# Contexts of six head pairs: one 129-column product for the high probabilities, parts joined on GpSimd

**Trace summary.** One profiled execution on the slowest core, in us unless ns is written; L12 is line 12 of the kernel. 1 busy time (PEld: TensorE's weight loads), 2 busy tenths in 40 slices (PEclk: granted clock), 3 DMA queues, 4 the chain that ended last, 5 costly groups with the idle time before them and its releaser, 6 DMA issues.

```text
span 233.5 us, 8464 instructions; the slowest of 8 cores (231.5 to 233.5 us)
## 1 busy us (share of the span) xinstructions
PE 225.3 (97%) x3046; PEld 167.7 (72%) x3046; DVE 175.1 (75%) x316; ACT 146.8 (63%) x223; POOL 174.1 (75%) x140
## 2 busy tenths in 40 slices
PE   6988889999999999999999999999999999999995
PEld 6922456566666756666675667689999989899995
DVE  2879659778888788888888889974768758856433
ACT  3276575676576666766857667466636467676771
POOL 5479789997667878496784968896993776976662
PEclk9999999999999999999999999999999999999999
DMA  4965744525507333560610350000000000000000
GB/s 123 257 200 139 169 106 114 182 70 136 182 3 173 90 128 70 135 180 6 163 42 1 75 135 3 0 3 3 3 3 3 4 3 3 0 3 28 3 3 22
DMA packets 11063, 17.32 MB, mean 74 GB/s; under 512 B 2040, under 2 KB 6160, under 8 KB 11024
## 3 DMA queue, kind: packets, MB, share of 16 engines
q1 hardware_dynamic: 10896, 16.77, 27.4%
q10 hardware_dynamic: 128, 0.02, 0.1%
HBM read 7.06 MB, written 0.26 MB: 31 GB/s over the span
## 4 chain that ended last, share of the span: by engine, by line
PE 87%; DVE 4%; SPq 2%; issue 2%; DMA 2%; ACT 1%; DVEq 0%; POOL 0%; POOLq 0%; ACTq 0%
PE psum L557 12%; PE psum L553 12%; PE psum L519 10%; PE psum L596 7%; PE psum L594 7%; PE psum L598 7%; PE psum L495 4%; PE psum L767 2%; PE psum L769 2%; PE psum L744 2%; PE psum L768 2%; PE psum L740 2%; PE psum L741 2%; PE psum L481 2%; PE psum L532 2%
## 5 line engine op out<-in xcount | busy, mean ns | idle before, releaser
L1053 POOL TENSOR_TENSOR probs_lo<-probs 128x1024 f16<-128x1024 f32 x48 | 97.0, 2032 | 31.1 <-ACT probs L899 30.1
L1139 DVE TENSOR_REDUCE mcol<-psum 128x1 f32<-128x1024 f32 x64 | 77.4, 1220 | 11.6 <-PE psum L519 11.3
L899 ACT ACTIVATE probs<-psum 128x1024 f32<-128x1024 f32 x64 | 65.5, 1025 | 31.0 <-PE psum L553 27.3
L594 PE MATMUL psum<-v_ext,probs 128*128 128x65 f16 x512 | 53.7, 193 | 0.0
L596 PE MATMUL psum<-v_ext,probs 128*128 128x64 f16 x512 | 53.7, 195 | 0.0
L598 PE MATMUL psum<-v_ext,probs_lo 128*128 128x65 f16 x512 | 53.5, 191 | 0.0
L594 PEld LDWEIGHTS psum<-v_ext,probs 128*128 128x128 bf16 x512 | 47.8, 97 | 5.7
L596 PEld LDWEIGHTS psum<-v_ext,probs 128*128 128x128 bf16 x512 | 47.6, 97 | 5.5
L598 PEld LDWEIGHTS psum<-v_ext,probs_lo 128*128 128x128 f16 x512 | 47.6, 99 | 0.0
L557 PE MATMUL psum<-q_both,k_stack 128*128 128x512 f16 (+1 forms) x160 | 38.1, 336 | 0.8 <-DMA k_one<-k_nat 0.8
L1071 POOL TENSOR_TENSOR h_lo<-h 128x256 f16<-128x256 f32 x49 | 31.1, 647 | 10.1 <-ACT h L937 9.4
(11 more groups left out here) (124 smaller groups left out, 424.9 us busy)
## 6 DMA issues: line engine op xcount, KB each, us to landing
stage<-late SPq DMA_DIRECT2D x9, 512.0 KB, 5.3
k_stack<-k_nat SPq DMA_DIRECT2D x32, 128.0 KB, 2.4
q_both<-q_nat SPq DMA_DIRECT2D x16, 128.0 KB, 2.4
k_one<-k_nat SPq DMA_DIRECT2D x16, 128.0 KB, 2.4
stage<-w_rest SPq DMA_DIRECT2D x3, 384.0 KB, 7.9
q_both<-q_nat SPq DMA_DIRECT2D x16, 64.0 KB, 2.0
xb<-x SPq DMA_DIRECT2D x2, 256.0 KB, 3.5
stage<-w_first SPq DMA_DIRECT2D x3, 128.0 KB, 4.6
```

The costliest lines, as they stand in the source:

```text
L594: pe.matmul(o, ph, v[:, 0:HEAD + 1], start=(kt == 0 and t == 0), stop=False, skip_group_check=True)
L899: nc.scalar.activation(probs[:, g % RING, :], unit_banks(("scores", g)).rearrange("p a b -> p (a b)"), ACT.Exp, scale=SCALE).then_inc(s_ex ...
L1053: nc.gpsimd.tensor_tensor(probs_lo[:, g % RING, :], p, high_half(p), ALU.subtract).then_inc(s_lop, 1)
L1139: nc.vector.reduce_max(mcol[:, pair % 2, h, t:t + 1], unit_banks(("max", m)), AX.XY).then_inc(s_red, 1)
```

**Timings so far.**

| what | before |
|---|---|
| time, median of 3 (lowest to highest) | 234.41 us (233.97 to 234.56) |
| profiled execution: time, span of its slowest core | 235.09 us, 233.5 us |
| spans of the 8 cores | 231.5 to 233.5 us |
| PE busy, share of the span | 225.3 us, 97% |
| weight loads (PEld), DVE, ACT, POOL busy | 72%, 75%, 63%, 75% |
| chain that ended last: PE, DVE, all others | 87%, 4%, under 3% each |
| L594, L596, L598: the three context matmuls, count of each | 512, 512, 512 |
| L1139: DVE row maximum of 128x1024, mean | 1220 ns |
| L1053: GpSimd low part of probabilities 128x1024, count, mean | 48, 2032 ns |
| L1159: DVE normalisation of a context 128x256, mean | 425 ns |
| granted TensorE clock | 1.0 of full speed in the whole span |

**Task.**

```python
def attn(x):                                    # x: 4 x 1024 x 128, after a layer norm
    q, k, v = (einsum('bsd,dhk->bshk', x, W) + b for W, b in ((Wq, bq), (Wk, bk), (Wv, bv)))
    attn = softmax(einsum('bqhk,bshk->bhqs', q, k) / sqrt(64))
    ctx = einsum('bhqs,bshk->bqhk', attn, v)
    y = x + einsum('bqhk,hkd->bqd', ctx, Wo) + bo
    return layernorm(y, 1e-3) * gamma + beta
def ffn(x):                                     # after a second layer norm
    route_w = softmax(x @ Wr + br); routed = top-2 of it, normalised
    h = relu(einsum('bsd,edh->ebsh', x, W1) + b1)
    return einsum('bse,ebsd->bsd', routed, einsum('ebsh,ehd->ebsd', h, W2) + b2)
x = x + attn(layernorm(x)); x = x + ffn(layernorm(x))
```

**Patch.** For pairs 0 to 5, three of the four query tiles get one matmul of 129 columns (high values, ones column, low values) in place of the 65-column and the 64-column one with the same stationary high probabilities; the fourth tile stays as it was, since the bank has 512 columns and 3 x 129 + 65 is 452. The high and the low values' sums now stand side by side. At a closing DVE multiplies all 387 columns of the three tiles by their reciprocals into a new buffer, parts, and the fourth tile's 64 columns into ctx; GpSimd adds the two halves of parts into ctx. The turning of a pair's context moves from step 4 to step 6 of the next pair, and changes places with a projection of values (v0).

```diff
--- before.py
+++ after.py
 
 
 CLOSE_BANK = [6] * (2 * SPLIT) + [6, 5] * 3 + [6, 4]
+SIDE_BY_SIDE = QT - 1
 FIRST_USE = {}
 for _g in range(TOTAL):
     _p, _h = step_parts(_g)[:2]
                 ("proj", 1, "v0"), ("rows", 1, 0), ("proj", 1, "v1")][s]
     if p < SPLIT:
         return [("proj", p + 2, "k0"), ("rows", p, 1), ("proj", p + 2, "k1"), ("proj", p + 2, "q"),
-                ("ctx", p - 1, 0), ("rows", p + 1, 0), ("proj", p + 1, "v0"), ("proj", p + 1, "v1")][s]
+                ("proj", p + 1, "v0"), ("rows", p + 1, 0), ("ctx", p - 1, 0), ("proj", p + 1, "v1")][s]
     return {0: ("rows", SPLIT, 1), 2: ("rows", SPLIT + 1, 0), 3: ("proj", SPLIT + 1, "v0"),
             4: ("proj", SPLIT + 1, "v1"), 5: ("rows", SPLIT + 1, 1), 6: ("ctx", SPLIT - 1, 0),
             9: ("ctx", SPLIT, 0), 11: CTX_BEHIND, 16: ("ctx", SPLIT, 1)}.get(g - SPLIT * STEPS)
         mcol, mrow = sb("mcol", [P, 2, 2, QT], F32), sb("mrow", [QT, 2, 2, P], F16)
         probs, probs_lo = sb("probs", [P, RING, 2 * 512], F32), sb("probs_lo", [P, RING, 2 * 512], F16)
         rden = sb("rden", [P, 2, QT], F32)
+        parts = sb("parts", [P, QT - 1, V1], F32)
         ctx = sb("ctx", [P, 2, QT, P], F32)
         cT_hi, cT_lo = sb("cT_hi", [P, PAIRS, QUERIES], F16), sb("cT_lo", [P, PAIRS, QUERIES], F16)
 
         s_stack_clear, s_rt_high, s_rt_stack = (sem(n) for n in ("routing_stack_cleared", "routing_hi_ready",
                                                                  "routing_stack_ready"))
         s_w2_first, s_last = sem("last_product_first_tile"), sem("last_expert_added")
+        s_parts, s_joined = sem("context_parts_ready"), sem("context_joined")
         s_ident0, s_ident, s_half = sem("ident_cleared"), sem("ident_ready"), sem("neg_half_ready")
         s_ones, s_one = sem("ones_rows_ready"), sem("ones_columns_ready")
         s_var, s_rstd = sem("ln1_variance"), sem("ln1_rstd")
                 pe.transpose(psum[0:QT, 7, 0:P], mcol[:, pair % 2, h, :], ident[:]).then_inc(s_mt, 1)
 
             def transpose_ctx(pair, half, use):
-                pe.wait_ge(s_ctx, CLOSED[pair, half])
+                if pair < SPLIT:
+                    pe.wait_ge(s_joined, CLOSED[pair, half])
+                else:
+                    pe.wait_ge(s_ctx, CLOSED[pair, half])
                 pe.wait_ge(*bank7_free(use))
                 for t in range(QT) if pair < SPLIT else range(HT * half, HT * (half + 1)):
                     ins = pe.transpose(psum[:, 7, t * P:(t + 1) * P], ctx[:, pair % 2, t, :], ident[:])
                     for t in range(nq // P):
                         c = slice(i * nq + t * P, i * nq + (t + 1) * P)
                         ph = high_half(probs[:, g % RING, :])[:, c]
-                        o = psum[:, bank, t * (HEAD + 1):(t + 1) * (HEAD + 1)]
-                        pe.matmul(o, ph, v[:, 0:HEAD + 1], start=(kt == 0 and t == 0), stop=False,
-                                  skip_group_check=True)
-                        pe.matmul(o[:, 0:HEAD], ph, v[:, HEAD + 1:V1], start=False, stop=False,
-                                  skip_group_check=True)
+                        first = kt == 0 and t == 0
+                        if pair < SPLIT:
+                            o = psum[:, bank, t * V1:t * V1 + HEAD + 1]
+                        else:
+                            o = psum[:, bank, t * (HEAD + 1):(t + 1) * (HEAD + 1)]
+                        if pair < SPLIT and t < SIDE_BY_SIDE:
+
+                            pe.matmul(psum[:, bank, t * V1:(t + 1) * V1], ph, v[:, 0:V1], start=first, stop=False,
+                                      skip_group_check=True)
+                        else:
+                            pe.matmul(o, ph, v[:, 0:HEAD + 1], start=first, stop=False, skip_group_check=True)
+                            pe.matmul(o[:, 0:HEAD], ph, v[:, HEAD + 1:V1], start=False, stop=False,
+                                      skip_group_check=True)
                         ins = pe.matmul(o, probs_lo[:, g % RING, c], v[:, 0:HEAD + 1], start=False,
                                         stop=(kt == KT - 1), skip_group_check=True)
                 ins.then_inc(s_pv, 1)
                 nc.gpsimd.tensor_tensor(rstd2[:, which, tt], var_eps2[:, which, tt], neg_half[:, tt],
                                         ALU.pow).then_inc(s_r2, 1)
 
+            def join_parts(g):
+                pair, h = step_parts(g)[:2]
+                n = CLOSING.index(g)
+                pool.wait_ge(s_parts, n + 1)
+                if h == 0 and pair >= 2:
+                    pool.wait_ge(s_ct, CTX_AT[pair - 2, 0] + 1)
+                nc.gpsimd.tensor_tensor(ctx[:, pair % 2, 0:SIDE_BY_SIDE, h * HEAD:(h + 1) * HEAD], parts[:, :, 0:HEAD],
+                                        parts[:, :, HEAD + 1:V1], ALU.add).then_inc(s_joined, 1)
+
             for g in range(TOTAL):
                 if g == TOTAL - STEPS - 1:
                     add_rows()
                     pool.wait_ge(s_exp, g + 1)
                     p = probs[:, g % RING, :]
                     nc.gpsimd.tensor_tensor(probs_lo[:, g % RING, :], p, high_half(p), ALU.subtract).then_inc(s_lop, 1)
+                if g >= LAG and closes(g - LAG) and step_parts(g - LAG)[0] < SPLIT:
+                    join_parts(g - LAG)
                 if g == STEPS - 2:
                     weights_high(2)
                     weights_low(2)
                 nc.vector.scalar_tensor_tensor(cT_lo[:, pair, q], psum[:, 7, q], cols[:, BV0 + pair:BV0 + pair + 1],
                                                cT_hi[:, pair, q], ALU.add, ALU.subtract).then_inc(s_ctl, 1)
 
+            def close_in_parts(pair, h, n):
+
+                wide, bank = SIDE_BY_SIDE * V1, CLOSE_BANK[n]
+                side = psum[:, bank, 0:wide].rearrange("p (t k) -> p t k", t=SIDE_BY_SIDE)
+                nc.vector.reciprocal(rden[:, n % 2, 0:SIDE_BY_SIDE], side[:, :, HEAD])
+                nc.vector.reciprocal(rden[:, n % 2, SIDE_BY_SIDE:QT],
+                                     psum[:, bank, wide + HEAD:wide + HEAD + 1]).then_inc(s_rc, 1)
+                if n > 0:
+                    dve.wait_ge(s_joined, n)
+                dve.wait_ge(s_rc, n + 1)
+                nc.vector.tensor_tensor(parts[:], side,
+                                        rden[:, n % 2, 0:SIDE_BY_SIDE].unsqueeze(2).to_broadcast([P, SIDE_BY_SIDE, V1]),
+                                        ALU.mult).then_inc(s_parts, 1)
+                if h == 0 and pair >= 2:
+                    dve.wait_ge(s_ct, CTX_AT[pair - 2, 0] + 1)
+                nc.vector.tensor_scalar(ctx[:, pair % 2, SIDE_BY_SIDE, h * HEAD:(h + 1) * HEAD],
+                                        psum[:, bank, wide:wide + HEAD], rden[:, n % 2, SIDE_BY_SIDE:QT], None,
+                                        ALU.mult).then_inc(s_ctx, 1)
+
             def close_context(g):
 
                 pair, h, keys, q0, nq = step_parts(g)
                 n, nt = CLOSING.index(g), nq // P
                 dve.wait_ge(s_pv, g + 1)
+                if pair < SPLIT:
+                    close_in_parts(pair, h, n)
+                    return
                 ps = psum[:, CLOSE_BANK[n], 0:nt * (HEAD + 1)].rearrange("p (t k) -> p t k", t=nt)
                 if h == 0 and pair >= 2:
                     before = 0 if pair - 2 < SPLIT else 1
```

**After the run.** Change in run time: +0.6%.

The changed kernel takes 235.91 us (median of 6 runs, 235.56 to 236.40) against 234.55 us of the kernel before (233.97 to 235.31): a ratio of 1.006, 95% interval 1.0038 to 1.0081, 1.4 us slower.

What follows compares the result with a forecast made beforehand. The prediction took PE's stream of matmuls to bound the six pairs' attention. PE's saving of 1.4 us less about 0.3 us taken back at the closings gave 1.1 us: 233.3 us, range 232.5 to 234.5.

Steps and rivals of the forecast that it cites:

- PE's stream bounds the attention, since it is busy 119.34 of 120 us: From 30 to 150 us PE's matmuls bound the six pairs' attention; DVE (100.60 us busy) and GpSimd (94.08) have slack.
- A merged product saves 5 ns, 1.4 us in 48 steps: On PE, one matmul of about 56 ns replaces two short ones of 61 ns; 288 in all save about 1.4 us.
- The closing takes DVE some 0.35 us more: At twelve closings on DVE: 387 columns about 0.14 us more, second reciprocal and 64-column product about 0.1 us each.
- the two prices of 0.1 us: At each closing on DVE, the second reciprocal and the 64-column product were to cost about 0.1 us each.
- Bank 7 is free about when PE comes, so stalls of a few tens of ns: At some closings PE stalls briefly for bank 7; together the added work takes back about 0.3 us.
- The slip at q's low half: Behind a closing on DVE, the projection's low half, which began at 113.51, starts about 0.1 us later.
- The prediction's way to slower: Longer closings delay DVE's low halves past bank 7's next use by 0.25 us, twelve times: 3 us, 236 us; slower 0.13.
- The joins fit into GpSimd's idle time: Joins on GpSimd take some 0.4 us each in idle time; the context is transposed two steps later, so nobody waits.

**Why the prediction was wrong.**

The main cause of the 1.4 us is the longer closing on DVE, its reading and dividing of a finished head's context. It occupies DVE for 1.01 us in place of 0.62, twelve times, and PE waits for what stands behind it in DVE's line. Two kernels that differ in the closing alone, both with merged products, the new order and no join, differ by 1.49 us over the steps of the attention, and measured 236.75 and 234.74 us. A closing 0.05 us shorter (one reciprocal in place of two) shortened the steps behind closings by 0.05 us each. The steps' sum of +1.57 us is made up of +0.17 for the new order, -0.25 for the merged products, +1.49 for the closing, and +0.16 by which the changed kernel differs from the one without the joins; gaps like those named at the end are its largest parts.

- *PE's stream bounds the attention, since it is busy 119.34 of 120 us.* This step failed first. In part of the steps the kernel before was balanced: at the turning of the row maxima, at q's projection and at the use behind q, PE came just when DVE had read bank 7, the one through which all these pass, and started 0.14 to 0.15 us after DVE's end. With four of a step's 64-column products left out of the kernel before, 0.12 us of PE, these three steps kept their length at full clock (2.20, 2.72 and 2.54 us). With merged products and the old closing, PE's saving was worth 0.25 us by the steps' lengths, not 1.4, and the kernel took 234.74 us against 234.69: steps without such a wait gained 0.86 us, and five others lost 0.61 us, most of it by a gap of 0.15 us on PE behind the row maxima, whose cause stays open. The Trainium skill's page "Perfetto Trace Analysis" (section "Identifying the Most-Contended Engine") says that TensorE's matmul busy share is no good measure of how near it is to its limit; this case agrees: the share was 119.34 before and 119.21 of 120 us after, with 288 matmuls fewer.
- *A merged product saves 5 ns, 1.4 us in 48 steps.* Right in size where nothing waits: 0.73 to 0.70 us per step's contexts.
- *The closing takes DVE some 0.35 us more.* Right: 0.38 us. Of the two prices of 0.1 us in it, which stood on no row, the 64-column product measured 0.19 us and the second reciprocal 0.05 us.
- *Bank 7 is free about when PE comes, so stalls of a few tens of ns; with the uses that follow each other about 0.3 us in all.* This is the term that was mis-sized: the closing alone cost 1.49 us. The slip at q's low half was judged well (0.08 us a pair: the step is 2.74 us with the old closing and 2.82 with the long one). Left out were the other half of the closings, which delay v1's low half and so k0 (2.65 to 2.93 us in the first pair, 2.65 to 2.78 in two others, within 0.06 us in the rest), and the steps from 45 to 48, where two reductions a step leave DVE no gap: there one closing lengthened a step by its whole 0.37 us (3.05 to 3.42). The prediction's way to slower, 0.25 us at all twelve closings, named the mechanism and overdid the size: 1.49 us are 0.12 us a closing. That it ends at 236 us, next to the measured 235.91, is luck: it took 3 us for the closings and kept the 1.4 us of saving, and both were off by more than 1 us.
- *The joins fit into GpSimd's idle time, and nobody waits for the context turned two steps later.* It held: without the joins the loss stays (236.75 us), and the order alone measured 234.83 us against 234.69. A join took 0.53 us, not 0.4.

Of the loss, 0.35 us is a gap on DVE in one step (2.70 against 2.35 us in every other kernel with merged products), in which nothing that the profile shows was waited for. With DVE's program twelve instructions shorter it was gone; its cause stays open, as does how much of the 235.91 us it makes, since it was not taken away alone.

**What to carry to other kernels.**

A full PE in a balanced kernel is no proof that its time counts: look, step by step, at how long after the release by the slower engine PE starts, and count a saving only in the steps where PE does not wait for that release. Price work that moves to another engine at each place where it stands, with what queues behind it on that engine: the same 0.38 us cost 0.08 us in one step, 0.13 in another and 0.37 where the engine had no gap. To find which part of a change costs, kernels that differ in one part alone and a table of step lengths told it within hundredths of a us, where the times could not.

**What the runs showed of the hardware that was not expected.**

Gaps of 0.15 and 0.35 us, in which the profile shows nothing that is waited for, came and went between kernels of nearly the same work. The shorter one stands on PE: in some kernels the scores start 0.28 us behind the turning of the row maxima in place of 0.12. With the merged products and the old closing that is so in four pairs on all eight cores; in the changed kernel it is so at step 16 on core 5 and not on the other seven. PE's wait ahead of the turning is not the cause, since kernels with the same wait of 0.07 us, or one of 0.16 us, start the scores after 0.12 or 0.13 us. The longer one stands on DVE, alike on all eight cores of the changed kernel, and is gone where DVE's program has fewer instructions.

The loading of instructions is a suspicion that the traces allow and that no run tested. In the kernels at full clock, each of the gaps of 0.28 us is followed by the start of a packet of the kind "instruction" on DMA queue q8, 0.8 to 1.5 us after the turning; yet such a packet follows about as closely behind some turnings without a gap (1.0 us at step 24 of the kernel with one reciprocal). Per pair PE's trace has 512 instructions in the merged kernels and 608 before, and in the merged kernels the gap comes back at the same step of each pair. On queue q14 two such packets start within 0.4 us of each other less than 1.2 us after DVE's gap in the changed kernel; in the other kernels the second comes 3 us or more after the first.
